# Weight preparation of two later layers moved beside the routing of the expert choice

**Profile.** The page is one execution under the profiler, slowest core; times in us unless marked ns, Lnnn a source line. Parts: engine busy times, 40 slices in busy tenths (PEclk is TensorE's granted clock), DMA queues, the critical chain, the costliest instruction groups (busy, mean ns, idle before and its releaser), DMA issues. The chain is left out here.

```text
span 3222.5 us, 56306 instructions
## 1 busy us (share of the span) xinstructions
PE 2800.8 (87%) x16922; PEld 2239.0 (69%) x16922; DVE 2371.6 (74%) x4339; ACT 1897.6 (59%) x3162; POOL 1005.3 (31%) x873
## 2 busy tenths in 40 slices
PE   8975999999999999519999999588855899799994
PEld 8975656666565665319999999488844688688883
DVE  4544888888888887678999999367736666577775
ACT  3343466666666666508888888244423677577773
POOL 0033000000000000204555555233302577466664
PEclk9988899999999999759999999699967899899997
DMA  1138443444344341002322222230040211277767
GB/s 51 33 131 280 67 67 54 55 65 55 54 65 57 52 65 23 27 11 81 90 83 86 86 90 86 70 122 0 0 158 14 89 48 48 85 241 243 251 194 229
DMA packets 149262, 290.48 MB, mean 90 GB/s; under 512 B 23006, under 2 KB 77981, under 8 KB 142220
## 3 DMA queue, kind: packets, MB, share of 16 engines
q1 hardware_dynamic: 135564, 264.13, 32.8%
q0 software_dynamic: 13568, 24.75, 2.2%
HBM read 203.15 MB, written 87.11 MB: 90 GB/s over the span
## 5 line engine op out<-in xcount | busy, mean ns | idle before, releaser
L843 DVE TENSOR_REDUCE part_max<-to_dve 128x1 f32<-128x374 f32 (+1 forms) x1536 | 743.7, 540 | 164.3 <-PE to_dve L753 148.7
L905 ACT ACTIVATE probs<-score 128x748 f32<-128x748 f32 x768 | 579.7, 794 | 404.6 <-PE score L773 403.5
L753 PE MATMUL to_dve<-k_stack,q_stack 127*128 127x374 f32 (+1 forms) x1536 | 509.2, 377 | 31.6 <-DMA k_stack<-k_parts 31.5
L753 PEld LDWEIGHTS to_dve<-k_stack,q_stack 127*128 127x128 f32 (+1 forms) x1536 | 272.6, 190 | 299.9 <-DVE part_max L843 251.9
L2477 DVE TENSOR_TENSOR m_hid_lo<-m_hid,m_hid_hi 128x512 fp32r<-128x512 f32 x408 | 286.3, 702 | 161.6 <-ACT m_hid_hi L2450 161.6
L773 PE MATMUL score<-q_stack,k_stack 128*128 128x374 f32 x1536 | 395.1, 339 | 0.0
L1374 DVE TENSOR_TENSOR f_hid_lo_c<-f_hid_c,f_hid_hi_c 128x748 fp32r<-128x748 f32 x256 | 349.5, 1374 | 43.1 <-ACT f_hid_hi_c L1357 41.3
L683 POOL TENSOR_TENSOR h<-h,o_rows 128x256 f32 (+2 forms) x96 | 49.3, 531 | 945.8 <-DVE o_rows L866 945.8
L1270 POOL TENSOR_TENSOR f_acc_c<-f_acc_c,f_gate_c 128x748 f32<-128x748 f32 x112 | 253.0, 2259 | 259.7 <-DVE f_gate_c L1390 259.4
L789 PE MATMUL o_sum<-probs,v_sb 128*17 128x374 f32 (+1 forms) x3072 | 315.8, 483 | 16.5 <-ACT o_cols L896 14.1
L1352 ACT ACTIVATE f_hid_c<-f_up_c,c_b 128x374 f32<-128x374 f32 x512 | 268.7, 571 | 76.1 <-DVE f_hid_lo_c L1374 52.0
(11 more groups left out here) (415 smaller groups left out, 6169.8 us busy)
## 6 DMA issues: line engine op xcount, KB each, us to landing
m_weights<-e_records SPq DMA_DIRECT2D x54, 1028.0 KB, 7.1
f_gate_c<-c_gates SPq DMA_DIRECT2D x128, 374.0 KB, 3.4
q_stack<-q_parts SPq DMA_DIRECT2D x128, 187.0 KB, 5.3
k_stack<-k_parts SPq DMA_DIRECT2D x128, 187.0 KB, 9.0
e_slots<-blank SPq DMA_DIRECT2D x54, 260.0 KB, 3.7
m_row_in<-e_slots SPq DMA_DIRECT2D x54, 260.0 KB, 3.2
m_weights<-e_sums SPq DMA_DIRECT2D x16, 640.0 KB
e_records<-rec_parts SPq DMA_DIRECT2D x16, 512.0 KB, 3.8
```

What stands on the lines that cost most here:

```text
L753: last = pe.matmul(ring[bank][0:ROWS[c], 0:HALF], q_stack[its_slot][0:MAX_ROW, head, c * P:c * P + ROWS[c]], k_stack[its_slot][0:MAX_ROW, ...
L843: dve.tensor_reduce(part_max[0:ROWS[c], head, c, half:half + 1], ring[bank][0:ROWS[c], 0:HALF], AX.X, ALU.max).then_inc(used, 1)
L905: act.activation(probs[:, s % 2, head, :, :], score[e % 2][:, :, 0:HALF], ACT.Exp).then_inc(prob_done, 1)
```

**Timings so far.**

| what | us |
|---|---|
| time, median of 3 | 3227.66 (3226.02 to 3228.4) |
| the profiled execution, its time and span | 3224.76, 3222.5 |
| busy: PE, DVE, ACT, POOL | 2800.8, 2371.6, 1897.6, 1005.3 |
| `route`, VectorE's first to last instruction | 1384.18 to 1443.10 |
| first VectorE instruction of the slice weights | 2034.09 |
| statistics in that stage (L193 to L205), VectorE | 2039.10 to 2042.07 |
| records, first and last VectorE instruction | 2369.59 to 2410.96 |
| statistics in the mixture's weights, VectorE | 2424.69 to 2427.67 |
| first row of the mixture's router | 2432.48 |
| f_hid_lo of the feed-forward (L1374), one instruction alone, and the mean | 0.94, 1.374 |
| SyncE's issue of one small load of weights | 0.48 to 0.66 |

**Task.**

```python
# L0: expert choice. Each of 8 experts takes the 187 tokens that want it most.
S = softmax(x @ Wg); G, I = top_k(swapaxes(S, 1, 2), k)
...
# L1: slice attention, 8 heads of 64, 32 slices
x_mid = (x @ W_in + b_in)  # by heads
q = softmax(x_mid @ Wq, over slices); k = softmax(x_mid @ Wk, over tokens); v = x_mid @ Wv
out = (q @ (k^T @ v)) @ W_out + b_out
...
# L1: mixture. 2 shared experts, 8 routed ones of which each token takes 2; width 512
shared = sum_n gelu(t @ sw1[n].T + sb1[n]) @ sw2[n].T + sb2[n]
routed = sum_e cw[:, e] * (gelu(t @ rw1[e].T + rb1[e]) @ rw2[e].T + rb2[e])
```

**Change tried.** The slice attention's and the mixture's weights are all prepared by `later_weights`, whose parts for SyncE, TensorE, ScalarE and GpSimd are put into the block of `route`; their results stay in SBUF in storage that is opened ahead of the expert choice, or in HBM (the routed experts' records). The 16 routed pieces are the first of 20, with the slice attention's products between them; the four shared pieces come last. ScalarE takes each turned piece out of PSUM twice, rounded and whole, and GpSimd subtracts, where VectorE did. The two later stages keep the statistics alone.

```diff
@@ -1045,7 +1045,7 @@
                                           ALU.add)
-def route(nc, g, logits, gates, k_tokens, k_experts, tag):
+def route(nc, g, logits, gates, k_tokens, k_experts, tag, later):
@@ -1131,20 +1131,29 @@
             @block.sync
             def _(sp):
+                later.sync(sp)
                 sp.wait_ge(whole, 1)
                 sp.dma_start(gates, gate_cols[:, :]).then_inc(kept, 16)
+                later.end(sp)
                 sp.wait_ge(kept, 16)
             @block.scalar
             def _(act):
                 act.wait_ge(chain, 2)
                 act.activation(flat, flat, ACT.Exp).then_inc(exped, 1)
+                later.scalar(act)
             @block.tensor
             def _(pe):
+                later.first(pe)
                 pe.wait_ge(copied, 1)
                 src = gate[:, :, :] if k_experts else probs[:, :, :, :].rearrange("p c b e -> p c (b e)")
                 turn_tiles(pe, g, turn, src).then_inc(turned, 1)
+                later.tensor(pe)
+
+            @block.gpsimd
+            def _(pool):
+                later.gpsimd(pool)
...
-def expert_choice(nc, g, w):
+def expert_choice(nc, g, w, records, d, e):
...
-            route(nc, g, logits, gates, K_TOKENS, None, "c")
+            with ExitStack() as beside:
+                route(nc, g, logits, gates, K_TOKENS, None, "c", later_weights(nc, beside, g, w, records, d, e))
...
+def later_weights(nc, ctx, g, w, records, d, e):
+    RING, LATE = 4, 2
+    pieces = [("routed", n, side) for n in range(E_N) for side in range(2)]
+    ROUTED_PIECES = len(pieces)
+    pieces += [("shared", n, side) for n in range(SHARED) for side in range(2)]
+    AHEAD = 2
+    SMALL_JOB, WIN_JOB, VO_JOB, QK_JOB, FOLD_JOB, BIAS_JOB, BK_JOB = 5, 6, 10, 14, 15, 19, 20
+    def job_of(n):
+        return n + (0 if n < 5 else 3 if n < 7 else 5 if n < 9 else 8 if n < 11 else 10)
...
+    small = [
+        (win_raw[:, :, :], w["L1_attn_W_in"].rearrange("d (h k) -> d h k", k=S_DIM)),
+        (wv_raw[:, :], w["L1_attn_Wv"]),
+        (b_in_raw[:, :], w["L1_attn_b_in"].rearrange("(h k) -> h k", k=S_DIM)),
+        (gate_raw[:, :], w["L1_ffn_gate_w"]),
+        (sb2_raw[:, :], w["L1_ffn_sb2"]),
+        (sb1_raw[:, :], w["L1_ffn_sb1"].rearrange("e (j f) -> (e j) f", f=P)),
+        (rb1_raw[:, :], w["L1_ffn_rb1"].rearrange("e (j f) -> (e j) f", f=P)),
+        (rb2_raw[:, :], w["L1_ffn_rb2"]),
+        (wqk[:, 0, :], w["L1_attn_Wq"]),
+        (wqk[:, 1, :], w["L1_attn_Wk"]),
+        (w_out[:, :, :], w["L1_attn_W_out"].rearrange("(h k) o -> k h o", k=S_DIM)),
+        (b_out[:, :], w["L1_attn_b_out"].unsqueeze(0).broadcast_to([P, P])),
+        (e.gate_bias[:, :], w["L1_ffn_gate_b"].unsqueeze(0).broadcast_to([P, E_N]))]
...
+    def piece_at(n):
+        kind, x, side = pieces[n]
+        if kind == "shared":
+            hi, lo = (e.w2_hi, e.w2_lo) if side else (e.w1_hi, e.w1_lo)
+            return hi[:, x * UNIT:(x + 1) * UNIT, :], lo[:, x * UNIT:(x + 1) * UNIT, :]
+        return parts[:, n % RING, 0, :, :], parts[:, n % RING, 1, :, :]
+    def sync(sp):
+        def store(n):
+            kind, x, side = pieces[n]
+            if kind == "shared":
+                return
+            sp.wait_ge(lo_done, n + 1)
+            sp.dma_start(records[x, :, side * 2 * HID_E:(side + 1) * 2 * HID_E],
+                         parts[:, n % RING, :, :, :].bitcast(F32).rearrange("p a k d -> p (a k d)")
+                         ).then_inc(stored[n % RING], 16)
+        for n, (kind, x, side) in enumerate(pieces):
+            if n == RING:
+                for dst, src in small:
+                    sp.dma_start(dst, src).then_inc(small_in, 16)
+            if n >= RING:
+                sp.wait_ge(turned, job_of(n - RING) + 1)
+            first, second = ("L1_ffn_sw1", "L1_ffn_sw2") if kind == "shared" else ("L1_ffn_rw1", "L1_ffn_rw2")
+            view = (w[second][x].rearrange("d (j f) -> d j f", f=P) if side else
+                    w[first][x].rearrange("(j f) d -> f j d", f=P))
+            sp.dma_start(raw[:, n % RING, :, :], view).then_inc(raw_in[n % RING], 16)
+            if n >= LATE:
+                store(n - LATE)
+        for n in range(len(pieces) - LATE, len(pieces)):
+            store(n)
+        sp.wait_ge(evacuated, SMALL_JOB + 1)
+        sp.dma_start(records[:, :, 4 * HID_E:REC].rearrange("e p c -> p e c"), records_bias[:, :, :]
+                     ).then_inc(bias_stored, 16)
+    def end(sp):
+        sp.wait_ge(bias_stored, 16)
+        for j in range(RING):
+            sp.wait_ge(stored[j], 16 * ROUTED_PIECES // RING)
+    def claim(pe, j):
+        if j >= RING:
+            pe.wait_ge(evacuated, j - RING + 1)
+    def turn_piece(pe, n):
+        j = job_of(n)
+        pe.wait_ge(raw_in[n % RING], 16 * (n // RING + 1))
+        claim(pe, j)
+        for k in range(UNIT):
+            last = pe.transpose(bank[j % RING][:, k * P:(k + 1) * P], raw[:, n % RING, k, :], g.ident[:, :])
+        last.then_inc(turned, 1)
+    def first(pe):
+        for n in range(AHEAD):
+            turn_piece(pe, n)
+    def tensor(pe):
+        for n in range(AHEAD, 5):
+            turn_piece(pe, n)
+        pe.wait_ge(small_in, 16 * len(small))
+        claim(pe, SMALL_JOB)
...
+        for k in range(2):
+            claim(pe, WIN_JOB + k)
+            for h in range(4):
+                last = pe.transpose(heads4(WIN_JOB + k)[0:S_DIM, h, :], win_raw[:, 4 * k + h, :], g.ident[:, :])
+            last.then_inc(turned, 1)
+        for n in range(5, 7):
+            turn_piece(pe, n)
+        for k in range(2):
+            claim(pe, VO_JOB + k)
+            for h in range(4):
+                last = pe.matmul(heads4(VO_JOB + k)[0:S_DIM, h, :], wv_t[:, :], w_out[:, 4 * k + h, :],
+                                 start=True, stop=True)
+            last.then_inc(turned, 1)
+        for n in range(7, 9):
+            turn_piece(pe, n)
...
+        claim(pe, BK_JOB)
+        for h in range(S_HEADS):
+            at = slice((h % 4) * SLICES, (h % 4 + 1) * SLICES)
+            last = pe.matmul(bank[BK_JOB % RING][at, h // 4:h // 4 + 1], wqk[:, 1, :], b_col[:, h:h + 1],
+                             start=True, stop=True)
+        last.then_inc(turned, 1)
+        for n in range(11, len(pieces)):
+            turn_piece(pe, n)
+    def scalar(act):
+        def round_piece(n):
+            j = job_of(n)
+            kind = pieces[n][0]
+            act.wait_ge(turned, j + 1)
+            if kind == "routed" and n >= RING:
+                act.wait_ge(stored[n % RING], 16 * (n // RING))
+            act.copy(piece_at(n)[0], heads4(j))
+            if n >= RING:
+                act.wait_ge(lo_done, n - RING + 1)
+            act.copy(whole[:, n % RING, :, :], heads4(j)).then_inc(evacuated, 1)
+        for n in range(5):
+            round_piece(n)
+        act.wait_ge(turned, SMALL_JOB + 1)
...
+    def gpsimd(pool):
+        def low_piece(n):
+            pool.wait_ge(evacuated, job_of(n) + 1)
+            hi, lo = piece_at(n)
+            pool.tensor_tensor(lo, whole[:, n % RING, :, :], hi.bitcast(F32), ALU.subtract).then_inc(lo_done, 1)
+        pool.memset(records_bias[:, :, :], 0.0).then_inc(bias_cleared, 1)
+        for n in range(5):
+            low_piece(n)
+        pool.wait_ge(evacuated, SMALL_JOB + 1)
...
-def slice_weights(nc, g, w, wqk_hi, wqk_lo, fold, bias_q, bias_k, bias_out):
...
-        slice_weights(nc, g, w, wqk_hi, wqk_lo, fold, bias_q, bias_k, bias_out)
+        weights_and_statistics(nc, g, [], "d", True)
...
-def expert_records(nc, g, w, records):
...
-def mixture(nc, g, w, slots, out):
+def mixture(nc, g, e, records, slots, out):
     N = B * TILES
-    BLOCKS = SHARED * UNIT
     with ExitStack() as ctx:
         def sb(name, shape, dt=F32):
             return ctx.enter_context(nc.sbuf_tensor(name, shape, dt))
-        records = nc.dram_tensor("e_records", (E_N, P, REC), F32, kind="Internal").ap()
         sums = nc.dram_tensor("e_sums", (TOP * N * P, P), F32, kind="Internal").ap()
-        expert_records(nc, g, w, records)
-        w1_hi, w1_lo = sb("e_w1_hi", [P, BLOCKS, P], F32R), sb("e_w1_lo", [P, BLOCKS, P], F32R)
-        w2_hi, w2_lo = sb("e_w2_hi", [P, BLOCKS, P], F32R), sb("e_w2_lo", [P, BLOCKS, P], F32R)
-        b1 = sb("e_b1", [P, 1, BLOCKS])
-        shared_b2 = sb("e_sb2", [P, 1, SHARED])
         rows = sb("e_rows", [P, N, RECORD])
         places = sb("e_places", [P, TOP, N], U32)
         second = sb("e_second", [P, TOP, N])
         table = sb("e_table", [P, ROUTED], I32)
         with ExitStack() as inner:
-            gate_bias = inner.enter_context(nc.sbuf_tensor("e_gate_b", [P, E_N], F32))
-            wg_hi = inner.enter_context(nc.sbuf_tensor("e_wg_hi", [P, 1, WIDE], F32R))
-            wg_lo = inner.enter_context(nc.sbuf_tensor("e_wg_lo", [P, 1, WIDE], F32R))
             logits = inner.enter_context(nc.sbuf_tensor("e_logits", [P, TILES, B, E_N], F32))
```

(204 more changed lines are left out.)

80 lines of the change are left out of this document (removed).

**Predicted.** No engine's throughput was taken to bound the kernel, but three stretches in series: routing, slice weights, mixture's weights. Savings of 35 and 58 us, together 93, less 5 to 6 us cost, net 87, gave 3141 us, range 3131 to 3157.

**After the run.** The edit saved 2.6% of the run time.

The kernel after takes 3141.86 us (median of 4, 3141.14 to 3143.22) against 3226.84 us (median of 4, 3225.44 to 3228.4): 85.0 us less, a ratio of 0.9735 with a 95% interval of 0.9723 to 0.9747. The profiled execution of after has a span of 3140.2 us, 82.3 us under the 3222.5 us of before.

A forecast was written before the change was run, and what follows sets the result against it.

The forecast's parts named there:

- The slice weights: Slice attention's weight stage: its start moves from near 2074.2 to near 2039.3, 35 us less, with only statistics left.
- The mixture's weights: Mixture's weight stage: the router's first row comes near 2374.5 instead of 2432.48, 58 us less.
- the 2 us put in: In each of the two weight stages: about 2 us for changing blocks, beside 3.0 us of statistics.
- The overhang: Routing: preparation of 57 to 65 us beside VectorE's chain of about 59 us ends 0 to 6 us later.
- the records' own time: Preparation in the routing: records took 41.4 us by themselves to their last subtraction, about 45 us with last stores.
- added shared pieces: Preparation in the routing: four shared pieces, estimated at 6 us.
- mostly in the slack: Preparation in the routing: the slice products were to run mostly in slack, with no separate size given.
- the gates' store: End of the routing: this store stands behind the preparation in SyncE's order, hence an overhang of 0 to 6 us.
- One more block that clears sixteen semaphores: Routing: clearing sixteen more semaphores in a block costs 2 us.
- two pieces turned ahead: Routing: two pieces turned ahead of the probabilities may hold VectorE's chain up for a microsecond.
- GpSimd and VectorE holding each other up: Routing: GpSimd's subtractions and VectorE's chain slow each other, chain grows 27 us, kernel 3250 us; chance of slower 0.02.

**Why the prediction held, and which of its terms did not.**

The prediction was 3141 us, from 93 us taken off the path and 5 to 6 us added; measured were 3141.86 us, 85.0 us less than before. The main cause of the outcome is that the two weight stages left the serial path and that VectorE's chain in the routing left the other engines room for them: by the traces of the whole kernel the slice stage shrank from 42.3 to 5.9 us and the mixture's from 65.6 to 6.3 us, 95.6 us together, and 12.8 us of it came back in the routing. With the slice weights alone moved the kernel took 3191.7 us, with the mixture's weights alone 3162.3 us, against 3226.3 us for the kernel before beside them.

- **The slice weights, predicted 35 us.** 36.4 us. Right: the stage was a chain of loads, TensorE products at the 1.2 GHz level and blocks, and nothing but its statistics (3.0 us predicted, 3.0 measured) had to stay.
- **The mixture's weights, predicted 58 us.** 59.2 us. Right for the same reason. Both terms were a little low because blocks followed each other faster than the 2 us put in: the next stage began 1.1 to 1.3 us after the statistics, and the statistics' own block some 0.45 us sooner than the one that it replaced.
- **The overhang, by which the routing grows because the preparation beside it ends later than VectorE's chain, predicted 0 to 6 us, cost in all 5 to 6.** This term was mis-sized: the routing grew by 12.8 us. The preparation was put at 57 to 65 us and took 73.4. The sum took the records' own time, added shared pieces (a piece is one of an expert's two weight matrices) and small loads, and let the slice products run "mostly in the slack". They did not: without them and seven of the thirteen small loads the preparation ends 56.8 us after the routing's start, with them at 73.4; 4.2 us of the difference stand at the fifth piece already, ahead of all products. TensorE takes 9.1 us for the products of the biases and 7.2 us for those with W_in at a granted clock of 0.50 (1.2 GHz). No piece is turned meanwhile, and SyncE goes 9 us without issuing a load (78 GB/s in a window of 8 us), since each load stands behind a store that waits for GpSimd's subtraction of an earlier piece. With the same work and only the stores one piece later in SyncE's order the preparation took 61.2 us, the routing grew by 2.8 us and not 12.8, and the kernel took 3129.7 us. So 10.0 us of the overhang went away with that order and no work was removed. By the estimate from TensorE's timelines about 5 us of this came through the granted clock, which stood at 1.00 (2.4 GHz) for 10 us in the profile of that run and at 0.50 for the same products in the kernel after; whether the order brings that clock is not shown.
- **What ends the block.** The prediction had the gates' store, behind the preparation in SyncE's order, as the one that ends late. It was issued at 1450.68 and had landed 4.2 us later, at 1454.9; GpSimd's last subtraction ended at 1457.34. The block ended with GpSimd.
- **One more block that clears sixteen semaphores, predicted 2 us, and a microsecond for two pieces turned ahead.** With the slice weights back in a stage of their own, the preparation ends before VectorE's chain and the gates' store is issued 58.95 us after the routing's start (58.94 before). The feed-forward then starts 5.12 us behind that issue and not 3.71: the block costs about 1.4 us. With the slice weights alone beside the routing, where eight semaphores are cleared, it is 4.30 us, 0.6 more. VectorE's wait for the turned probabilities was 1.66 us before and after, so the early pieces cost nothing.
- **GpSimd and VectorE holding each other up** (the strongest way to a slower kernel, 3250 us). It did not happen: VectorE's chain took 57.98 us from first to last start, before and after, with 22.3 us of GpSimd's work beside it.

So the figure came within 1 us though the traces give 82.3 us and not 87: the savings were 2.6 us more than said, the cost about 7 us more, and the medians moved by 2.7 us more than the profiled pair. The mechanism was right; that the figure came this close is partly luck, since these errors run against each other. Between executions, stretches with the same code differ by some microseconds (the part behind the mixture router's first row took 785.8 to 791.5 us over six profiles, the slice attention 292.6 to 294.7), so the 1.3 us by which the slice attention was longer after the change carries no cause. Not tried: the small loads in another queue. In the kernel after they are issued in one row for 7 us ahead of the fifth piece, and TensorE waits 6.3 us for that piece; how much of this is lost for good is open. Nor was the kernel run with the products left out and all thirteen small loads kept, which would part the two.

**What to carry to other kernels.**

Preparation that depends on no activation can go beside a stage in which one engine works alone; here it saved nearly all of its stage, read from the trace as the time between the last instruction before it and the first behind it, less what must stay. Size the stretch it moves to not by each engine's total but as a pipeline of its own: parts that fit beside VectorE's 58.9 us when each is alone there (the 20 pieces were done after 56.8 us, the slice products after 31.4 us) may stick out together (73.4 us), if long products stand between turns and one in-order queue issues both loads and stores. There, putting the stores one step further behind the loads took 10.0 us off the routing and 12.1 us off the kernel, some of it through a higher granted clock.

**What the runs showed of the hardware.**

VectorE's maxima and replacements (one SBUF input, 128x748, 0.94 and 0.92 us) were not slowed by GpSimd's subtractions beside them: all 24 rounds kept their times. One with two SBUF inputs was, when GpSimd had started first. In the kernel with each piece's store one load later, the last instruction of the routing's chain, 0.94 us in the other kernels, met a subtraction of GpSimd (GpSimd's and VectorE's timeline):

```profile
1441.52 1.26 POOL L1776 TENSOR_TENSOR e_w_lo<-l_whole,e_w_hi 128x512 fp32r<-128x512 f32 x1 [0.79 <-ACT l_whole L1727]
1441.59 1.99 DVE L1129 SCALAR_TENSOR_TENSOR gate_cols_c<-work_c,cols_c 128x748 f32<-128x748 f32 x1
```

It started 0.07 us behind GpSimd's and took 1.99 us, 1.05 us more, which is nearly what was left of GpSimd's instruction (1.19 us). The other way round GpSimd paid: in the kernel after, VectorE's scaling of the probabilities by one over their sum (two SBUF inputs, from 1388.65) kept its 0.96 us, and GpSimd's subtraction, which started at 1389.26 within it, took 1.49 us where the next one took 1.27. The Trainium skill, page "SBUF — State Buffer", section "Who interferes with whom", says that a VectorE instruction with at most one SBUF input, outside the two-port modes, does not contend with GpSimd, and one with two contends with a GpSimd instruction that reads SBUF; this trace agrees on both, with 0.94 us kept by the maxima and 0.94 us grown to 1.99.

TensorE's granted clock did not simply follow its busy time. In the kernel after, TensorE was busy without a pause from 1414.3 to 1436.3, and the granted clock was 0.50 (1.2 GHz) in the windows of all of it; it had been 1.00 from about 1410 to 1413. In the kernel with the stores one load later it was 1.00 from 1408 to 1418 and fell to 0.50 again while TensorE stayed busy. The same products with W_in took 7.2 us in the one and 3.8 us in the other. What decides between the two levels here is left open.
